# Moving weight loads and one context product in an eight-core decoder kernel

## The chip, the cores and the metric

The kernel runs on the eight cores of one Trainium2 chip. Each core runs the same program on its own copy of the inputs, and no core waits for another. Each core has a matrix engine (TensorE, PE in the profile, with its weight loads shown as PEld), a vector engine (VectorE, DVE), an activation engine (ScalarE, ACT), a general engine (GpSimd, POOL) and an engine that here issues all transfers (SyncE, SP), beside 16 DMA engines. The metric is the time in microseconds of the slowest core; of several runs the median counts.

## The reference

A decoder of four layers runs on eight sequences of 56 tokens of width 128. Every layer adds three parts to the running x: a self-mixing part, a cross attention to a context of 1500 rows, and a feed-forward part. The change lies in the cross attention and the feed-forward part of layer 0:

```python
x = x + L0_attn(layernorm(x))
x = x + L0_xattn(layernorm(x), ctx)      # 8 heads of 16, rotary positions
x = x + L0_ffn(layernorm(x))             # attention of 16 heads of 64, then 8 experts
x = x + L1_attn(layernorm(x))
x = x + L1_xattn(layernorm(x), ctx, ctx) # (q ctx^T) ctx, softmax over width
...
# L0_xattn
q, k, v = rope(x @ Wq.T), rope(ctx @ Wk.T), ctx @ Wv.T
out = softmax(q k^T, per head) @ v @ Wout.T
# L0_ffn
q, k, v = l2norm(h @ Wq) * q_scale, l2norm(h @ Wk) * k_scale, h @ Wv
out = causal_softmax(10 q k^T) @ v @ Wo
moe = sum over 8 experts of gate_e * (gelu(h' @ w1_e + b1_e) @ w2_e + b2_e)
```

## The kernel before

Every core holds all eight sequences, called slots 0 to 7, with its own sequence as slot 0, and computes layer 0 and layer 1 for all of them. Order between the engines is written out by hand with semaphores: each engine runs its own list of instructions in order and waits for counts.

The layer-0 cross attention (`x0_pe`, `x0_act`, `x0_dve`, `x0_pool`, `x0_sp`) works in steps b = -1 to 8. Step b computes the scores and the products with the values of slot b, finds the maxima of slot b + 1's scores, and prepares the keys of slot b + 3. Within a step, 13 places are filled by a plan in text (`X0_PLAN`); step -1, the head, has a plan of its own (`X0_HEAD`) with `HEAD_MAXIMA`, the number of maxima in each of its places. A letter and a number name one piece of work, done by every engine that has a part in it: T splits a third of the transposed context into a high and a low half (ScalarE, then GpSimd), K and R project it to keys and rotated keys (TensorE, then VectorE), H splits the keys, V projects values, G forms a quarter of the context product and N copies it out, DG and SH turn the maxima into shifts and spread them by a matmul, F finishes a slot, and Q in the head rotates (Q0) and splits (Q1) the queries of slots 2 to 7. The product called G here is ctx^T ctx of a slot, 12 matmuls in four pieces of three (each shows as two instructions in the profile); layer 1's cross attention uses it. Slot 2's product was issued outside the plan, in `x0_pe`, two pieces ahead of the query rows and two behind them.

Before step -1, `x0_pe` normalizes x, projects all queries, waits until VectorE has split those of slots 0 and 1 (`x0_split` 2), and spreads them to the rows of the stacked heads (`QUERY_ROWS`). ScalarE copies these out, and the maxima of slot 0 can begin. `keep_clock(n, times)` issues products whose results nobody reads into bank n.

All transfers stand in one list on SP. A slot's keys are written to memory (`keep_keys`) and read back in another layout (`stack_keys`, three transfers); `load_ctx` fetches a slot's context, 125 partitions of 6 KB, into a buffer that the next slot's load overwrites, and waits for the earlier slot's product (`g_ready`). The weights of the layer-0 feed-forward part lie in `WB`: columns 0 to 3071 the projections of queries, keys and values, then the output projection `wo`, then the experts' `w1` and `w2` of 4096 columns each; one column is 512 bytes. `WIDE_LOADS` says at the end of which step which columns are fetched, to which place and with which semaphore. The last 4500 columns serve as the third buffer of the context's halves and of the keys until slot 5 is done.

GpSimd splits the projections into halves in steps 5 to 7 (`split_proj`, lines 1059 to 1065). ScalarE begins to split the experts' weights in the layer-0 feed-forward attention, two pieces for each slot (`split_expert_act`, line 1116), and GpSimd finishes them (lines 1123 and 1124). A split of ScalarE waits for `big0_in`, which counts 16 for each of three transfers. `x_is(n)` waits for the end of the n-th part: 1 is the start of the layer-0 cross attention, 2 its end.

Of the kernel before, what the change touches and what calls it, by code (L numbers as in the profile page):

```python
# [16 lines left out]
B, S, D = 8, 56, 128  # L17
# [73 lines left out]

X0_HEAD = "T0 T1 T2|N0||K0 R0|H0|K1 R1|H1|K2 R2|Q0|DG0|SH0|Q1|H2"
HEAD_MAXIMA = (0, 2, 2, 2, 1, 1, 1, 1, 2, 0, 0, 0, 0)

# [48 lines left out]
def build(nc, small, big0, big1, ctx, ctxt, mrow, mcol, rope, pads, out, scratch):  # L143
# [5 lines left out]
    with es:  # L149
# [5 lines left out]
        def sem(name):  # L155

            if name not in made:
                made[name] = es.enter_context(nc.semaphore(name))
            return made[name]
# [619 lines left out]
        def stack_keys(sp, slot):  # L779
# [8 lines left out]
        WIDE_LOADS = {  # L788
            0: (0, BAT["wo"], 0, "proj_in"),
            1: (BAT["w1"], THIRD_CTXT, BAT["w1"], "big0_in"),  # L790
            6: (THIRD_CTXT, NBIG, THIRD_CTXT, "big0_in"),
            8: (BAT["wo"], BAT["w1"], 0, "big0_in"),
        }
        BIG1_PARTS = [(1024, 4096), (4096, 6144), (6144, 8192), (8192, 10240), (10240, NBIG)]

        def x0_sp(sp):
# [10 lines left out]
            def step(b, has_d, has_c, has_b):  # L807
                if b == -1:
                    load_ctxt(sp, 3)
                    sp.wait_ge(sem("x0_split"), 4)  # L810
                    sp.dma_start(qscr[:, :, 2 * S:T], QH[:, :, 2 * S:T]).then_inc(sem("scratch_out"), 16)
                    sp.wait_ge(sem("scratch_out"), 16 * 2)
                if has_b:
                    if 0 <= b < B - 4:
                        load_ctxt(sp, b + 4)
                    keep_keys(sp, b + 3)

                    need(sp, "s_ready", (b + 1) * KJ)
                    need(sp, "m_ready", 12 if b < 0 else 0)
                    stack_queries(b + 3)  # L820
                    stack_keys(sp, b + 3)
                if b in (-1, 3):
                    load_ctx(sp, 3 if b < 0 else 4)
                if b == 5:
                    load_late(sp, 5)
                if b in (6, 7):
                    load_late(sp, b)
                if b in WIDE_LOADS:
                    load_wide(sp, b)
# [6 lines left out]
        def x0_pe(pe):  # L836
# [5 lines left out]
            read = {0: ("x0_split", 2), 1: ("q_stacked", 2), 2: ("q_stacked", 2), 5: ("x0_split", 1), 7: ("g_copied", 2)}  # L842
            for c in (0, 1):
                prep_pe(pe, "G", 2, c, 7, read)
            pe.wait_ge(sem("rest_in"), 16)
# [7 lines left out]
            last.then_inc(sem("x0_ends"), 1)  # L853
            for c in (2, 3):
                prep_pe(pe, "G", 2, c, 7, read)

# [252 lines left out]
        def split_expert_act(act, i):  # L1109

            act.wait_ge(sem("big0_in"), 48)
            if i >= 4:
# [161 lines left out]
        def l0f_pe(pe):  # L1274
# [74 lines left out]
            pe.wait_ge(sem("l0f_oc"), B)  # L1349
            pe.wait_ge(sem("big0_in"), 48)  # L1350
            for g in range(8):
# [981 lines left out]
        def load_wide(sp, b):  # L2333

            first, end, place, signal = WIDE_LOADS[b]
            if b < 1:
                sp.wait_ge(*x_is(1))
            if place == 0 and first:

                sp.wait_ge(sem("proj_split"), 6)  # L2340
            if end == NBIG:

                sp.wait_ge(sem("s_ready"), b * KJ)
            sp.dma_start(WB[:, place:place + end - first], big0[:, first:end]).then_inc(sem(signal), 16)

        @block.sync
        def _(sp):
# [20 lines left out]
            stack_keys(sp, 0)  # L2368
            keep_keys(sp, 1)
            load_ctx(sp, 2)  # L2370
            stack_keys(sp, 1)
            x0_sp(sp)

            sp.wait_ge(*x_is(2))
            sp.wait_ge(sem("late_g"), 1)
# [238 lines left out]
```

## Time and profile before

| | |
|---|---|
| time, median of 3 runs | 641.81 us (640.86 to 642.43) |
| profiled execution, time | 644.69 us |
| its span, slowest core (core 1) | 642.9 us |
| spans of the eight cores | 623.6 to 642.9 us |
| TensorE busy | 560.9 us (87%) |
| VectorE, ScalarE, GpSimd busy | 346.0, 333.1, 206.8 us |
| moved by DMA | 52.97 MB, mean 82 GB/s |
| chain that ended last | TensorE 50%, VectorE 24%, ScalarE 9%, DMA 7%, issue 5%, GpSimd 5% |

The profile is of one execution on the slowest core, and its times start at that core's first instruction. All matmuls are recorded under the helper's line 256, so they are told apart by operands and shape: `R 125x128` is the context product, `QH 128x112` the query rows, `KS,QS 96x500` a maximum's scores, `QS,KS 97x112` a step's scores, `DG,SEL` the matmul that spreads the shifts, `IDH` a filler. On VectorE line 1021 finds a maximum.

### The profile page before, as it was taken

Reading aid. Unit: us, or ns where it says so; the run is one execution under the profiler, and the core shown is the slowest. Engines: PE = TensorE matmul, PEld = TensorE weight load, DVE = VectorE, ACT = ScalarE, POOL = GpSimd, SP = SyncE. Lnnn points to the kernel's source line nnn. Section 1 sums busy time; section 2 is a strip of 40 time slices with the busy share of each in tenths; the row PEclk is TensorE's granted clock in tenths of the full one; section 3 lists DMA queues with packets and bytes.
Section 4 is the critical chain, followed back from the end, with each engine's and each line's share of the span. In section 5 each row is a group of like instructions: output and inputs, shape, how many; then the busy total and the mean of one; then the engine's idle time right before and its main releaser. Section 6 shows DMA issues by size and latency. Waiting matters only on the chain.

```text
span 642.9 us, 14147 instructions; the slowest of 8 cores (623.6 to 642.9 us)
## 1 busy us (share of the span) xinstructions
PE 560.9 (87%) x5983; PEld 367.0 (57%) x5983; DVE 346.0 (54%) x672; ACT 333.1 (52%) x630; POOL 206.8 (32%) x168
## 2 busy tenths in 40 slices
PE   4979888578999999999979888997779889999897
PEld 2335665334666567677447554444657677566566
DVE  1488432176666775612477623664564563653563
ACT  2122444024645655564967625996437465277373
POOL 1593322053644557800209990000035710000000
PEclk8587789775999999999999876999899998899998
DMA  8610145515488653851000010001711615200000
GB/s 259 208 45 2 49 88 155 93 49 141 139 240 256 168 139 126 203 160 55 8 2 3 1 34 0 2 2 47 313 49 49 80 21 71 30 2 2 2 2 3
DMA packets 14244, 52.97 MB, mean 82 GB/s; under 512 B 4444, under 2 KB 4700, under 8 KB 12902
## 3 DMA queue, kind: packets, MB, share of 16 engines
q1 hardware_dynamic: 14182, 52.07, 30.3%
q8 instruction: 47, 0.77, 0.5%
q14 instruction: 15, 0.12, 0.1%
HBM read 44.18 MB, written 7.89 MB: 81 GB/s over the span
## 4 chain that ended last, share of the span: by engine, by line
PE 50%; DVE 24%; ACT 9%; DMA 7%; issue 5%; POOL 5%; SPq 0%; DVEq 0%; ACTq 0%; POOLq 0%
PE PS L256 49%; DMA R<-ctx 5%; DVE MX L1021 4%; DVE KS L704 2%; DVE MX L2156 2%; POOL WB L1123 2%; DMA W<-small 2%; POOL WB L1124 2%; ACT R L1374 1%; ACT R L1382 1%; DVE PX L534 1%; ACT RS L320 1%; DVE DG L1043 1%; ACT KS L1180 1%; DVE Z L555 1%
## 5 line engine op out<-in xcount | busy, mean ns | idle before, releaser
L1021 DVE TENSOR_REDUCE MX<-PS 128x1 f32<-128x500 f32 x96 | 60.3, 673 | 31.7 <-PE PS L256 31.2
L256 PE MATMUL PS<-IDH 128*128 128x256 f16 x504 | 69.6, 282 | 0.0
L256 PEld LDWEIGHTS PS<-IDH 128*128 128x128 f16 x504 | 50.1, 104 | 12.0 <-issue 3.0
L714 POOL TENSOR_TENSOR KS<-KS 128x500 f32<-128x500 f32 x24 | 29.8, 1240 | 81.1 <-DVE KS L704 81.1
L256 PEld LDWEIGHTS PS<-QS,KS 97*125 97x125 f16 (+1 forms) x480 | 45.3, 144 | 14.5 <-issue 3.5
L256 PE MATMUL PS<-QS,KS 97*125 97x112 f16 (+1 forms) x480 | 49.7, 228 | 0.7 <-ACT QS L960 0.7
L256 PE MATMUL PS<-KS,QS 96*128 96x500 f16 (+1 forms) x120 | 46.2, 416 | 4.5 <-DVE MX L1021 2.1
L256 PE MATMUL PS<-QS,WB 128*128 128x448 f16 (+1 forms) x240 | 46.4, 311 | 0.0
L1861 POOL TENSOR_SCALAR WB<-WB 128x512 f32<-128x512 f32 x8 | 12.6, 1579 | 101.5 <-ACT DG L1849 80.4
L256 PE MATMUL PS<-KS 56*64 56x56 f32 (+3 forms) x616 | 31.4, 237 | 9.5 <-DVE KS L1695 2.3
L256 PE MATMUL PS<-R 125*128 125x128 f32 (+2 forms) x202 | 32.6, 313 | 7.4 <-DMA R<-ctx 7.1
L256 PEld LDWEIGHTS PS<-KS 64*64 64x64 f32 (+3 forms) x616 | 28.9, 150 | 16.7 <-ACT KS L1405 5.0
L704 DVE TENSOR_TENSOR KS<-PS,KS 128x500 f32<-128x500 f32 x48 | 30.4, 669 | 13.7 <-PE PS L256 13.6
L256 PEld LDWEIGHTS PS<-R 125*128 125x128 f32 (+2 forms) x202 | 28.9, 218 | 13.3 <-issue 12.0
L256 PEld LDWEIGHTS PS<-QS,WB 128*128 128x128 f16 (+1 forms) x240 | 22.9, 116 | 20.5 <-issue 9.3
L2156 DVE TENSOR_REDUCE MX<-PS 128x1 f32<-128x500 f32 x48 | 30.3, 673 | 7.8 <-PE PS L256 7.6
L1123 POOL TENSOR_SCALAR WB<-WB 128x512 f32<-128x512 f32 x16 | 24.9, 1558 | 27.0 <-ACT WB L1116 27.0
L256 PE MATMUL PS<-R,WSO 128*128 128x500 f16 x126 | 33.2, 393 | 0.2 <-DVE R L1561 0.2
L693 ACT ACTIVATE R<-KS 128x500 f16<-128x500 f32 x24 | 14.9, 620 | 33.8 <-POOL KS L714 33.8
L717 POOL TENSOR_TENSOR R<-KS,R 128x500 f16<-128x500 f32 x24 | 27.1, 1139 | 9.3 <-ACT R L693 8.8
L1202 DVE TENSOR_TENSOR KS<-KS 128x448 f16<-128x448 f32 x32 | 19.4, 623 | 18.4 <-ACT KS L1180 18.4
L312 ACT ACTIVATE SQ<-PS 128x224 f32<-128x224 f32 (+1 forms) x27 | 8.6, 321 | 35.7 <-PE PS L256 35.5
(374 smaller groups left out, 1196.7 us busy)
## 6 DMA issues: line engine op xcount, KB each, us to landing
KS<-k_halves SPq DMA_DIRECT2D x26, 375.0 KB, 6.8
k_halves<-R SPq DMA_DIRECT2D x10, 750.0 KB, 3.9
R<-ctxt SPq DMA_DIRECT2D x9, 750.0 KB, 13.1
R<-ctx SPq DMA_DIRECT2D x8, 750.0 KB
WB<-big SPq DMA_DIRECT2D x4, 1024.0 KB, 13.7
WB<-big SPq DMA_DIRECT2D x2, 1536.0 KB, 9.9
W<-small SPq DMA_DIRECT2D x1, 2280.5 KB, 11.7
WB<-k_halves SPq DMA_DIRECT2D x6, 375.0 KB, 5.5
```

The lines of the kernel that those rows point to most:

```text
L256: return PE.matmul(out_, l, r, start=start, stop=stop, skip_group_check=skip)
L312: A.activation(part(name, SQ, h), centred(name, h), ACT.Square).then_inc(sem("square_ready"), 1)
L693: A.activation(KHL[:, 0, cut], KT[:, c, 0, :], ACT.Copy).then_inc(sem("k_high"), 1)
L704: V.tensor_tensor(KT[:, c, r, :], PS[:, n, 0:500], ROPE_K[:, r * SK + c * 500:r * SK + (c + 1) * 500], ALU.mult).then_inc(sem("k_free"), 1)
L714: G.tensor_tensor(KT[:, c, 0, :], KT[:, c, 0, :], KT[:, c, 1, :], ALU.add).then_inc(sem("k_whole"), 1)
L717: G.tensor_tensor(KHL[:, 1, cut], KT[:, c, 0, :], KHL[:, 0, cut], ALU.subtract).then_inc(sem("k_split"), 1)
L1021: V.tensor_reduce(MX[:, u1, c:c + 1], PS[:, MAX_BANKS[c % len(MAX_BANKS)], 0:500], AX.X, ALU.max).then_inc(sem("m_done"), 1)
L1123: link(pool, "pool_chain", G.tensor_scalar(raw, raw, SPLIT_GAIN, None, ALU.mult))
L1124: G.tensor_tensor(halves[:, 1], raw, halves[:, 0], ALU.subtract).then_inc(sem("proj_split"), 1)
L1202: V.tensor_tensor(HH[:, m % 4, 1, :], HW[:, m % 4, :], HH[:, m % 4, 0, :], ALU.subtract).then_inc(sem("l0f_low"), 1)
L1861: link(pool, "pool_chain", G.tensor_scalar(raw, raw, SPLIT_GAIN, None, ALU.mult))
L2156: V.tensor_reduce(MX[:, o, c:c + 1], PS[:, OWN_MAX_BANKS[c % 3], 0:500], AX.X, ALU.max).then_inc(sem("own_max"), 1)
```

## The change

The experts' weights `w1` and `w2` are fetched in one transfer after the end of the layer-0 cross attention (a new entry 9, issued behind the steps), where they were fetched in two parts in steps 1 and 6; `big0_in` so counts two transfers. The projections are fetched in step 4, where it was step 0. In the preamble slot 1's keys are read back before slot 2's context is fetched, where it was after. The four pieces of slot 2's context product move from around the query rows into the head's plan, behind Q0, after all of slot 0's maxima; fillers (six and four products) stand in their old places, and N0, the copy, moves from the head's second place to the place of DG0. The head gets one place more.

```diff
--- before.py
+++ after.py
@@ -89,8 +89,8 @@
 
 X0_PLAN = "G0|G1 T0|G2 T1|G3 T2|N0||K0 R0|DG0 K1|R1 SH0 V0|K2 R2 H0|V1 H1|V2 F0 H2|"
 
-X0_HEAD = "T0 T1 T2|N0||K0 R0|H0|K1 R1|H1|K2 R2|Q0|DG0|SH0|Q1|H2"
-HEAD_MAXIMA = (0, 2, 2, 2, 1, 1, 1, 1, 2, 0, 0, 0, 0)
+X0_HEAD = "T0 T1 T2|||K0 R0|H0|K1 R1|H1|K2 R2|Q0|G0 G1 G2 G3|DG0 N0|SH0|Q1|H2"
+HEAD_MAXIMA = (0, 2, 2, 2, 1, 1, 1, 1, 2, 0, 0, 0, 0, 0)
 
 X0_BANKS = {"F0": 2, "K0": 7, "R0": 2, "K1": 7, "R1": 1, "K2": 1, "R2": 2, "G0": 7,
             "G1": 7, "G2": 7, "G3": 7, "V0": 7, "V1": 1, "V2": 7, "SH0": 2}
@@ -786,10 +786,9 @@
 
 
         WIDE_LOADS = {
-            0: (0, BAT["wo"], 0, "proj_in"),
-            1: (BAT["w1"], THIRD_CTXT, BAT["w1"], "big0_in"),
-            6: (THIRD_CTXT, NBIG, THIRD_CTXT, "big0_in"),
+            4: (0, BAT["wo"], 0, "proj_in"),
             8: (BAT["wo"], BAT["w1"], 0, "big0_in"),
+            9: (BAT["w1"], NBIG, BAT["w1"], "big0_in"),
         }
         BIG1_PARTS = [(1024, 4096), (4096, 6144), (6144, 8192), (8192, 10240), (10240, NBIG)]
 
@@ -825,7 +824,7 @@
                     load_late(sp, 5)
                 if b in (6, 7):
                     load_late(sp, b)
-                if b in WIDE_LOADS:
+                if b in WIDE_LOADS and b <= B:
                     load_wide(sp, b)
 
             steps0(step)
@@ -840,8 +839,7 @@
                 mm(PS[:, QUERY_BANKS[n][0], cols], w("l0x_q"), Y[:, cols]).then_inc(sem("x0_ends"), 1)
                 mm(PS[:, QUERY_BANKS[n][1], cols], w("l0x_qr"), Y[:, cols]).then_inc(sem("x0_ends"), 1)
             read = {0: ("x0_split", 2), 1: ("q_stacked", 2), 2: ("q_stacked", 2), 5: ("x0_split", 1), 7: ("g_copied", 2)}
-            for c in (0, 1):
-                prep_pe(pe, "G", 2, c, 7, read)
+            keep_clock(5, 6)
             pe.wait_ge(sem("rest_in"), 16)
             pe.wait_ge(sem("x0_split"), 2)
             for g in range(G0):
@@ -851,8 +849,7 @@
                         last = mm(PS[r0:r1, 1 + g // 2, at_:at_ + 2 * S], QUERY_ROWS[:, rows_ + r0:rows_ + r1],
                                   QH[:, x, 0:2 * S])
             last.then_inc(sem("x0_ends"), 1)
-            for c in (2, 3):
-                prep_pe(pe, "G", 2, c, 7, read)
+            keep_clock(5, 4)
 
             def step(b, has_d, has_c, has_b):
                 u, u1 = b % 2, (b + 1) % 2
@@ -1108,7 +1105,7 @@
 
         def split_expert_act(act, i):
 
-            act.wait_ge(sem("big0_in"), 48)
+            act.wait_ge(sem("big0_in"), 32)
             if i >= 4:
                 act.wait_ge(sem("proj_split"), 6 + i - 3)
             else:
@@ -1347,7 +1344,7 @@
                                   PT[:, b % 2, g * 128 + 64 * h:g * 128 + 64 * h + S])
                 last.then_inc(sem("l0f_o"), 1)
             pe.wait_ge(sem("l0f_oc"), B)
-            pe.wait_ge(sem("big0_in"), 48)
+            pe.wait_ge(sem("big0_in"), 32)
             for g in range(8):
                 last = mm(bank(2), WB[:, g * 128:(g + 1) * 128], OA[:, g, :], g == 0, g == 7)
             last.then_inc(sem("l0f_proj"), 1)
@@ -2333,14 +2330,12 @@
         def load_wide(sp, b):
 
             first, end, place, signal = WIDE_LOADS[b]
-            if b < 1:
-                sp.wait_ge(*x_is(1))
             if place == 0 and first:
 
                 sp.wait_ge(sem("proj_split"), 6)
             if end == NBIG:
 
-                sp.wait_ge(sem("s_ready"), b * KJ)
+                sp.wait_ge(*x_is(2))
             sp.dma_start(WB[:, place:place + end - first], big0[:, first:end]).then_inc(sem(signal), 16)
 
         @block.sync
@@ -2367,11 +2362,11 @@
             sp.wait_ge(sem("scratch_out"), 16)
             stack_keys(sp, 0)
             keep_keys(sp, 1)
+            stack_keys(sp, 1)
             load_ctx(sp, 2)
-            stack_keys(sp, 1)
             x0_sp(sp)
 
-            sp.wait_ge(*x_is(2))
+            load_wide(sp, 9)
             sp.wait_ge(sem("late_g"), 1)
             sp.dma_start(CXO, ctxt[0]).then_inc(sem("own_ctx_in"), 16)
```

## Rows read from the trace of the kernel before

**Rows 1.** Spans and mean granted clock of each core.

```profile
core 1: 642.9 us, clock 0.907
...
core 7: 640.4 us, clock 0.911
```

**Rows 2.** The page's 40 slices: granted clock of TensorE in tenths.

```profile
PEclk8587789775999999999999876999899998899998
```

**Rows 3.** Timeline of TensorE, core 1: start, us, what, count, [idle before it].

```profile
101.78 2.92 PE L256 MATMUL PS<-R 125*128 125x128 f32 x24 [0.67 <-DMA R<-ctx]
...
106.39 0.82 PE L256 MATMUL PS<-IDH 128*128 128x256 f16 x6
...
114.19 1.84 PE L256 MATMUL PS<-Y,W 128*128 128x112 f32 x8 [0.26 <-DVE Y L348]
122.43 2.90 PE L256 MATMUL PS<-R 125*128 125x128 f32 x12 [6.40 <-DMA R<-ctx]
125.26 3.59 PE L256 MATMUL PS<-QH,W 128*64 128x112 f16 x16
...
146.50 0.38 PE L256 MATMUL PS<-DG,SEL 128*128 128x512 f16 x1 [3.86 <-DVE DG L1043]
147.55 0.68 PE L256 MATMUL PS<-QS,KS 97*125 97x112 f16 x4 [0.68 <-ACT QS L960]
...
164.10 0.38 PE L256 MATMUL PS<-DG,SEL 128*128 128x512 f16 x1 [0.16 <-DVE DG L1043]
```

**Rows 4.** The same timeline on core 7.

```profile
120.93 2.90 PE L256 MATMUL PS<-R 125*128 125x128 f32 x12 [7.62 <-DMA R<-ctx]
```

**Rows 5.** Windows, core 1: length, busy by engine, granted clock, DMA share, GB/s.

```profile
107.00:108.00 1.00, 0.21 (x2) 0.00 (x0) 0.75 (x3) 0.98 (x4) 0.00 (x0) 1.00 0.34 115
122.50:132.00 9.50, 9.50 (x42) 7.21 (x42) 0.00 (x0) 2.75 (x6) 1.50 (x2) 0.50 0.04 10
132.00:147.00 15.00, 9.64 (x31) 3.01 (x29) 13.53 (x24) 1.35 (x4) 7.70 (x7) 0.83 0.17 53
147.00:162.00 15.00, 14.45 (x147) 8.53 (x148) 9.61 (x17) 6.82 (x13) 4.53 (x4) 0.54 0.69 170
```

**Rows 6.** Timeline of VectorE, core 1.

```profile
115.82 0.27 DVE L1006 TENSOR_TENSOR QH<-Z,QH 128x112 f16<-128x112 f32 x1
132.17 4.01 DVE L1021 TENSOR_REDUCE MX<-PS 128x1 f32<-128x500 f32 x6 [16.07 <-PE PS L256]
```

**Rows 7.** Timeline of ScalarE, core 1.

```profile
128.95 0.97 ACT L948 ACTIVATE QS<-PS 96x448 f16<-96x448 f32 x2 [15.33 <-PE PS L256]
```

**Rows 8.** Timeline of SP's DMA issues, core 1.

```profile
111.25 1.25 SPq L783 DMA_DIRECT2D KS<-k_halves  x3
...
254.42 1.37 SPq L783 DMA_DIRECT2D KS<-k_halves  x3
```

**Rows 9.** The chain that ended last: start us, us, what.

```profile
104.73 17.57 DMA R<-ctx
```

**Rows 10.** Timeline of TensorE, core 1, step 1 of the cross attention.

```profile
170.01 0.39 PE L256 MATMUL PS<-QS,KS 97*125 97x112 f16 x4
...
182.50 0.38 PE L256 MATMUL PS<-DG,SEL 128*128 128x512 f16 x1 [0.18 <-DVE DG L1043]
```

**Rows 11.** DMA issues, 155 to 400 us: what, count, KB, us to landing.

```profile
WB<-big SPq DMA_DIRECT2D x1, 1536.0 KB, 11.7
```

**Rows 12.** Timeline of GpSimd, core 1: first and last instruction of the six splits.

```profile
250.13 1.49 POOL L1063 TENSOR_SCALAR WB<-WB 128x512 f32<-128x512 f32 x1
...
269.81 1.16 POOL L1065 TENSOR_TENSOR WB<-WB 128x512 f16<-128x512 f32 x1
```

**Rows 13.** Timeline of TensorE, core 1: the first projection of the feed-forward stage.

```profile
302.03 1.87 PE L256 MATMUL PS<-QS,WB 128*128 128x448 f16 x9
```

**Rows 14.** Timeline of VectorE, core 1: the end of the cross attention.

```profile
294.13 0.62 DVE L1053 TENSOR_TENSOR W<-W,PS 128x448 f32<-128x448 f32 x1 [1.29 <-PE PS L256]
```

**Rows 15.** Timeline of ScalarE, core 1: the first split of the experts' weights.

```profile
337.46 1.14 ACT L1116 ACTIVATE WB<-WB 128x512 f16<-128x512 f32 x2
```

## The prediction

> **What bounds the kernel now.** I read the spans of the cores first [rows 1]: core 1 is the slowest with 642.9 us, core 7 follows 2.5 us behind it. Nothing in the kernel joins the cores, so the time is that of one core, and I work on core 1. Next the page's row of the granted clock [rows 2]: it stands at 9 (90% or more) in the 11th to 20th of the 40 slices, which hold most of the layer-0 cross attention, but at 7, 7 and 5 in the 8th to 10th, about 113 to 161 us. Something there stops TensorE. The timeline of TensorE shows where [rows 3]: the query projections end at 114.19 + 1.84 = 116.03, and then TensorE sits still for 6.40 us, until the context of slot 2 lands at 122.43. It next stands 3.86 us ahead of the matmul that spreads the shifts (146.50), this time behind VectorE. Core 7 waits even longer for the context, 7.62 us [rows 4]. After each of these holes the clock is at its lower level: the windows show 0.50 (1.2 GHz) from 122.5 to 132 and 0.54 from 147 to 162 [rows 5]. From 161 on the steps of the cross attention follow one another at full clock with no transfer in the way.
>
> **The context product of slot 2.** All times are those of the trace of before, so what comes later shifts as a whole. Before, half of it stands ahead of the query rows and half behind them, at the half clock: 2.90 us for six of its twelve products, the same again for the rest, and 3.59 us for the query rows between [rows 3]. After, the twelve stand behind the keys of slot 2 and slot 0's maxima, and six and four filler products take the old places.
>
> What the maxima wait for then: VectorE has split the queries of slots 0 and 1 at 115.82 + 0.27 = 116.09, but its first maximum starts only at 132.17 [rows 6]. This is 16.1 us in which VectorE is idle, and the head's sequence hangs on it. Rebuilt for the new order at the higher clock: TensorE is free at 116.03; six fillers take 0.82 us (the six in [rows 3]) and end at 116.85; the query rows take 1.80 (half of 3.59) and end at 118.65; ScalarE copies slot 0's queries 0.1 later, in half of the 0.97 us that two copies take [rows 7], to 119.25; the four fillers (0.55) end before that; a matmul of this width takes 0.38 (the spreading one, [rows 3]). The first maximum starts at about 119.8, so **12.4 us** are gained. At the lower clock the same chain is 1.64 + 3.59 + 0.1 + 0.5, then the rest of the fillers (they need 1.10) and 0.6 for the matmul: 123.0, a gain of 9.2. I take the higher clock, since both low windows follow a hole [rows 3, 5] and this hole is gone.
>
> From the first maximum to the matmul that spreads the shifts VectorE has work for 13.53 of the 15 us [rows 5]; I leave this stretch as long as it is. At most its 1.5 us of idle time could go.
>
> The product in its new place: the hole of 3.86 us ahead of the spreading matmul [rows 3] takes it. Twenty-four matmuls of this kind took 2.92 us at the higher clock (101.78), so it costs nothing; at the lower clock 2 x 2.90 = 5.80, that is 1.9 more than the hole. Its landing: the load now stands on SP behind slot 1's key loads, which were issued at 111.25 and took 1.25 to issue [rows 8]. So the load leaves at 112.5 at the latest. Before, it took 17.57 us from its issue at 104.73 to its landing [rows 9]. The same again is 130.1; TensorE arrives at 146.50 - 3.86 - 12.4 = 130.2. No wait, but no room either by this bound. The slot's keys, written out just before it, no longer share the queue with the load, so slot 1's key loads leave earlier than 111.25 and the load with them: I take no wait.
>
> The window at 107 shows how the load moves: the DMA engines are busy to 0.34 and carry 115 GB/s [rows 5]. The Trainium skill, "DMA: Bandwidth & Descriptors", section "Why a DMA increments its semaphore by 16 and not by 1", says that a transfer uses the largest number of engines, 16 at most, that divides its outer dimension: for these 125 partitions 5 of 16, or 0.31, and the trace agrees with 0.34. By the rate per engine on that page (27 GiB/s) I estimate 5.3 us for the load alone, so that it would land near 118 and leave 12 us of room; by the row's 17.57 us there is none. The sum is the same by both, and the rule takes chance away from the third rival.
>
> **The clock in step 0.** Step 0 runs from 147.55 to the spreading matmul at 164.10, 16.55 us at a mean clock of 0.54 [rows 3, 5]. The same slots of step 1, with two more value products in them, take 170.01 to 182.50, 12.49 us, in slices whose clock is at 9 or more [rows 2, 10]. If the product fills the hole ahead of step 0 and the clock stays, step 0 gains **4.1 us**; if the clock still falls, nothing. I take the gain, as both holes are then filled with matmuls.
>
> **The weights.** The projections' 1536 KB go from step 0 to step 4, behind the key loads of slot 7, issued from 254.42 on and through at 255.8 [rows 8]. In step 0 the same load, also between a step's key loads and one 750 KB load, took 11.7 us to land [rows 11]. So it lands at 267.5. GpSimd's six splits, which ran from 250.13 to 270.97 [rows 12], then end at 288.3. TensorE wants them at 302.03 [rows 13]: 13.7 us of cover, which each us that the load is late eats; behind it the next one costs a us. ScalarE and VectorE don't wait for these splits, and GpSimd has no other work in steps 5 to 8. Slot 5's context, now queued behind this load, is used only in the last step. On SP the load of the output weights now waits for the splits until 288.3 (before: 271), and the experts' load behind it waits for the end of the cross attention anyway.
>
> The experts' 4096 KB now start when that end is reached, at 294.13 + 0.62 = 294.75 [rows 14], instead of in steps 1 and 6. ScalarE wants them for its first split at 337.46 [rows 15], 42.7 us later. From the slowest of the nearest rows, 1536 KB in 11.7 us among other loads, 4.7 MB (with the output weights) take 35 us. That is hidden by 7.7 us; alone on the queue it should be well below. The context of the own slot is queued behind it; its user is GpSimd, which then waits for ScalarE's same split at 337.46, so the cover is the same. The removed loads of steps 0, 1 and 6 free the queue there, but no step waits for a transfer, so I count nothing.
>
> **Sum.** 12.4 + 4.1 = 16.5 us off core 1. The profiled execution took 644.69 us, 1.8 more than its span, and would take 628.2. The median of the runs shown is 641.81, 2.9 below the profiled one; the same 16.5 off gives **625.3**. Core 7 has the longer wait, so I expect it to stay behind core 1.
>
> **The rivals.**
> 1. The clock falls again ahead of step 0, because the head keeps TensorE only partly busy. Then only 12.4 us are gained: 629.4. For it: the clock of 0.83 in the head, with holes in it [rows 5]. Chance 0.18.
> 2. The clock is low from the query rows on and stays so to the end of step 0: 9.2 - 1.9 = 7.3 us gained, 634.5. Against it: TensorE is idle nowhere for long after 116. Chance 0.09.
> 3. The context of slot 2 is late in its new place too. The wait moves from the query rows to the spreading matmul. From 17.6 us after the issue at 112.5 on each us costs one; four more cost 4, and the clock of step 0 with them (4.1): 633.4. Chance 0.06.
> 4. Slower than before: the experts' weights land after 337.46. All eight cores ask for 4.7 MB at nearly the same time, and ScalarE stops in the middle of the layer-0 attention of the feed-forward stage, with its copies of the values and of the transposed weights queued behind the wait, so TensorE and VectorE stop too. It costs from 42.7 us on, that is below 110 GB/s, and ends above the time before only from 59 us on, below 80 GB/s; at 70 GB/s the load takes 67 us, 24.7 are waited and the time is 650. The 134 GB/s of the load in step 0 speak against it. Chance 0.04.
> 5. The change doesn't do what it says: the maxima wait for something else that ends with the old context wait, as slot 0's keys, whose landing no row shows. Then the time is 641.8. Against it: they were fetched ahead of the load that TensorE waits for, on the same queue. Chance 0.03.
>
> **How the numbers follow.** Forecast 0.60, rivals 0.18, 0.09, 0.06, 0.04, 0.03. About 0.3% is what a measurement of this kernel can tell from no change, and only rival 5 falls within it, so faster 0.93, same 0.03, slower 0.04. The range takes in the forecast, rivals 1 and 3 (0.84). Its upper end is 634.0; its lower end is the forecast less the 1.5 us of idle time in the head and 0.3% of measurement: 622.0.
>
> **What would show it.** Right: no wait of TensorE for the context ahead of the query rows; VectorE's first maximum about 3.7 us after the split queries instead of 16.1; the twelve products inside the gap before the spreading matmul; 1.00 in step 0 and some 12.5 us for its slots; GpSimd's splits ending 14 us ahead of the first projection; no wait of ScalarE's expert split for a transfer. Wrong: a wait for the context at the new place, a clock of 0.5 in step 0, or a stop of ScalarE at the experts' first split.

## The result and the profile after

The changed kernel takes 639.26 us (median of 20 runs) against 643.89 us for the kernel before on the same chip (20 runs): a ratio of 0.994, with a 95% interval of 0.991 to 0.997. It is faster by 0.6%, some 4 us; the forecast was 16.5 us. The profiled execution took 639.62 us. In some executions two or four cores hold a granted clock of 0.81 through most of the cross attention; the ratios leave disturbed executions out, and the table below leaves out such cores.

The spans of three cores and the page's row of the granted clock (rows 1 and 2 have those of before):

```profile
core 1: 626.3 us, clock 0.930
core 2: 637.6 us, clock 0.919
...
core 7: 637.6 us, clock 0.924
```

```profile
PEclk9988788779999998599999686998999998899998
```

Core 1, the slowest before, went from 642.9 to 626.3 us. Core 2 and core 7 are now the slowest, with 637.6. The clock row is that of core 2, where before it was core 1's: the 7, 7, 5 of before in the 8th to 10th slice is now 7, 7, 9, and there is a new 5 in the 17th slice, from about 255 us on, where before stood a 9.

To see all cores at once I cut each core's cross attention at events of the timelines: the split of slots 0 and 1's queries, the first maximum, and the spreading matmuls (`DG,SEL`), which stand once per step. "Wait" runs from the split to the first maximum, "head" from there to the first spreading matmul, then the steps from one spreading matmul to the next, and "tail" from the seventh step's to the end of the cross attention. Means over the cores, in us:

```
kernel                         wait  head  step0 step1 2to5  step6 tail  sum    largest sum
before                         13.2  13.8  17.3  18.8  77.5  15.4  19.5  175.5  178.7
after                           4.3  14.3  16.7  19.5  77.8  19.0  18.8  170.5  174.9
```

The wait shrank by 8.9 us in the mean. Against that stand +0.5 in the head, +0.6 in step 1, +0.3 in steps 2 to 5 and +3.6 in step 6; step 0 gave only 0.5 and the tail 0.7. The largest sum of a core fell by 3.8 us, close to the measured gain. Where these come from is in five views.

Core 1's own 16.6 us look like the forecast of 16.5, but that is chance: only 10.4 of them lie between the split and the end of the cross attention (178.7 to 168.2). The split itself came 4.9 us earlier in this execution (111.2 for 116.1; on core 7 it came 1.2 later), and the stretch behind the cross attention was 1.3 us shorter.

**The wait and the head.** TensorE's timeline on core 1, beside [rows 3], and VectorE's, beside [rows 6]:

```profile
109.31 1.84 PE L256 MATMUL PS<-Y,W 128*128 128x112 f32 x8 [0.23 <-DVE Y L348]
...
111.74 2.63 PE L256 MATMUL PS<-QH,W 128*64 128x112 f16 x16
...
125.50 2.84 PE L256 MATMUL PS<-R 125*128 125x128 f32 x24
129.30 0.38 PE L256 MATMUL PS<-DG,SEL 128*128 128x512 f16 x1 [0.95 <-DVE DG L1040]
130.35 0.44 PE L256 MATMUL PS<-QS,KS 97*125 97x112 f16 x4 [0.68 <-ACT QS L957]
...
146.05 0.38 PE L256 MATMUL PS<-DG,SEL 128*128 128x512 f16 x1 [0.16 <-DVE DG L1040]
```

```profile
110.95 0.27 DVE L1003 TENSOR_TENSOR QH<-Z,QH 128x112 f16<-128x112 f32 x1
115.49 3.02 DVE L1018 TENSOR_REDUCE MX<-PS 128x1 f32<-128x500 f32 x5 [4.27 <-PE PS L256]
```

No wait for the context is left ahead of the query rows (111.74) nor ahead of the moved product (125.50), which takes 2.84 us inside the old hole of 3.86. The first maximum comes 4.27 us behind the split, where it came 16.08 us behind it.

**Step 0.** Windows of core 1: length, busy time by engine (TensorE, its weight loads, VectorE, ScalarE, GpSimd, with the number of instructions), granted clock, DMA share, GB/s, beside [rows 5]:

```profile
118.00:124.00 6.00, 5.63 (x18) 2.15 (x19) 5.14 (x9) 0.62 (x1) 3.45 (x4) 0.72 0.43 134
...
129.50:134.00 4.50, 3.28 (x19) 1.77 (x19) 3.63 (x8) 3.80 (x8) 2.98 (x3) 0.82 0.14 42
134.00:145.00 11.00, 11.00 (x152) 6.79 (x150) 7.24 (x12) 3.18 (x6) 2.35 (x3) 0.61 0.81 188
```

The clock still falls, once in the head and again in step 0: TensorE was busy 3.28 of the 4.5 us from 129.5 on, with the wait of 0.68 us seen above in them and the one of 0.95 just ahead, and then runs at a mean of 0.61 for 11 us.

**Step 1.** ScalarE on core 5, and TensorE behind it:

```profile
158.27 0.62 ACT L685 ACTIVATE R<-R 128x500 f16<-128x500 f32 x1 [2.76 <-DMA R<-ctxt]
```

```profile
159.37 0.67 PE L256 MATMUL PS<-QS,KS 97*125 97x112 f16 x4 [1.94 <-ACT SQ L962]
```

This is new on five cores (0.45 to 2.76 us; before, no core has it in step 1): ScalarE's copy of slot 4's transposed context stands in ScalarE's order ahead of the exponentials, and waits for its load. On core 5 the clock falls behind it, and its step 1 takes 24.1 us instead of 18.4.

**Step 6.** TensorE on core 2, then windows of the same core:

```profile
248.85 0.37 PE L256 MATMUL PS<-SQ,VA 125*17 125x56 f32 x10
250.93 0.29 PE L256 MATMUL PS<-SQ,VA 125*17 125x56 f32 x6 [1.71 <-issue]
...
253.24 0.68 PE L256 MATMUL PS<-QS,KS 97*125 97x112 f16 x4
```

```profile
228.00:247.50 19.50, 18.51 (x353) 14.12 (x354) 10.51 (x19) 10.65 (x23) 5.39 (x5) 1.00 0.54 150
247.50:251.00 3.50, 1.79 (x48) 1.48 (x48) 0.00 (x0) 1.94 (x4) 0.00 (x0) 1.00 0.93 379
251.00:268.50 17.50, 17.15 (x219) 11.72 (x220) 9.96 (x17) 4.95 (x9) 13.95 (x13) 0.50 0.33 135
```

Sixteen value products, which wait for nothing among themselves, are torn apart after the tenth: TensorE stands for 1.71 us, put down to "issue", that is, to no semaphore. All eight cores stop at this very instruction, core 6 for 0.48 us, the others for 0.99 to 2.38. At that time the DMA engines are busy to 0.93. On cores 2, 3 and 7 the clock then falls to 0.50 (1.2 GHz), here for 17 us, and step 6 takes 22.0 to 22.7 us instead of 15.2 to 16.1.

Such stops are not new, only their place is. In the kernel before, all eight cores stop in step 7, in the tail, for 0.60 to 1.12 us, also inside a group of sixteen value products and put down to "issue" (core 1):

```profile
278.35 0.36 PE L256 MATMUL PS<-XC,VA 125*17 125x56 f32 x10 [0.88 <-issue]
```

In the changed kernel no stop of 0.45 us or more put down to "issue" is left in the tail, which fits the tail's gain.

**The weights.** GpSimd's first and last split instruction on core 1, the first projection, and two kinds of DMA issue from 140 us on (count, KB each, us to landing), beside [rows 11 to 13]:

```profile
252.51 1.49 POOL L1060 TENSOR_SCALAR WB<-WB 128x512 f32<-128x512 f32 x1 [18.70 <-DMA WB<-big]
...
271.66 1.16 POOL L1062 TENSOR_TENSOR WB<-WB 128x512 f16<-128x512 f32 x1
```

```profile
286.73 1.87 PE L256 MATMUL PS<-QS,WB 128*128 128x448 f16 x9
```

```profile
WB<-big SPq DMA_DIRECT2D x1, 4096.0 KB, 15.0
...
WB<-big SPq DMA_DIRECT2D x1, 1536.0 KB, 12.8
```

The splits end at 272.82, 13.9 us ahead of the first projection. The experts' 4 MB land within 15.0 us, and ScalarE's splits of them wait for no transfer; the stretch behind the cross attention is 0.5 us shorter than before in the mean. As consumers of data, the moved loads cost nothing.

### The profile page after: what moved, and what is told of

It is laid out like the page before. It is cut to its first block, busy times and chain, and to the rows that moved or that the text cites. A ratio compares the mean times of both kernels' runs of the same rounds, so it can differ in the third digit from the quotient of the medians.

```text
span 637.6 us, 14165 instructions; the slowest of 8 cores (616.1 to 637.6 us)
## 1 busy us (share of the span) xinstructions
PE 563.7 (88%) x5993; PEld 370.4 (58%) x5993; DVE 346.4 (54%) x672; ACT 333.8 (52%) x630; POOL 207.1 (32%) x168
## 4 chain that ended last, share of the span: by engine, by line
PE 46%; DVE 21%; DMA 10%; ACT 10%; issue 6%; POOL 5%; SPq 1%; ACTq 0%; DVEq 0%; POOLq 0%
PE PS L256 45%; DMA R<-ctx 4%; DMA R<-ctxt 2%; DVE MX L1018 2%; POOL WB L1120 2%; DVE MX L2153 2%; DMA W<-small 2%; DVE KS L704 2%; POOL WB L1121 2%; DMA k_halves<-R 1%; ACT R L1371 1%; ACT R L1379 1%; ACT RS L320 1%; DVE PX L534 1%; DVE PX L549 1%
## 5 line engine op out<-in xcount | busy, mean ns | idle before, releaser
L256 PE MATMUL PS<-IDH 128*128 128x256 f16 x514 | 72.1, 285 | 0.0
L256 PEld LDWEIGHTS PS<-IDH 128*128 128x128 f16 x514 | 51.5, 105 | 12.9 <-issue 3.7
L256 PEld LDWEIGHTS PS<-QS,KS 97*125 97x125 f16 (+1 forms) x480 | 47.3, 150 | 16.3 <-issue 4.4
L256 PE MATMUL PS<-QS,KS 97*125 97x112 f16 (+1 forms) x480 | 51.9, 235 | 1.2 <-ACT QS L957 0.7
L256 PE MATMUL PS<-KS,QS 96*128 96x500 f16 (+1 forms) x120 | 47.6, 435 | 4.7 <-DVE MX L1018 2.3
L704 DVE TENSOR_TENSOR KS<-PS,KS 128x500 f32<-128x500 f32 x48 | 30.3, 669 | 13.8 <-PE PS L256 13.7
L2153 DVE TENSOR_REDUCE MX<-PS 128x1 f32<-128x500 f32 x48 | 30.3, 672 | 7.8 <-PE PS L256 7.6
L256 PE MATMUL PS<-R 125*128 125x128 f32 (+2 forms) x202 | 29.7, 294 | 0.7 <-DVE AO L1031 0.4
L256 PEld LDWEIGHTS PS<-R 125*128 125x128 f32 (+2 forms) x202 | 26.4, 201 | 6.6 <-issue 5.2
```

Source lines behind the costliest of these rows:

```text
L256: return PE.matmul(out_, l, r, start=start, stop=stop, skip_group_check=skip)
L704: V.tensor_tensor(KT[:, c, r, :], PS[:, n, 0:500], ROPE_K[:, r * SK + c * 500:r * SK + (c + 1) * 500], ALU.mult).then_inc(sem("k_free"), 1)
L2153: V.tensor_reduce(MX[:, o, c:c + 1], PS[:, OWN_MAX_BANKS[c % 3], 0:500], AX.X, ALU.max).then_inc(sem("own_max"), 1)
```

## The experiments

The theory after the first look, A: the 8.9 us were gained, and were lost again to things that the moved loads and the faster head set off. The rival, B, differs from case to case and stands in each expectation. The table has the stages of all kernels, and ratios to the kernel before on the same chip where the runs gave one:

```
kernel                         wait  head  step0 step1 2to5  step6 tail  sum    largest sum  ratio
context alone                   4.3  14.2  16.7  19.2  78.6  15.5  21.4  169.9  179.2        -
weights alone                  13.5  14.1  17.1  19.1  77.5  16.4  18.4  176.1  179.8        1.010 (1.002-1.018)
projections in step 2           4.3  14.1  17.2  18.4  77.9  15.4  18.4  165.6  166.7        0.986 (0.981-0.991)
projections in pieces           4.3  14.4  16.3  20.1  78.7  17.6  18.9  170.2  175.1        0.992 (0.986-0.999)
change again                    4.3  14.3  17.1  19.4  77.9  18.7  18.9  170.5  174.9        0.990 (0.985-0.994)
transposed context first        4.3  14.2  17.0  18.4  78.0  20.3  19.6  171.9  174.7        -
step 2 and context first        4.3  14.6  17.0  18.4  78.0  15.5  18.4  166.2  167.4        0.975 (0.969-0.982)
the same and fillers            4.3  12.9  13.7  18.4  78.7  15.2  18.4  161.6  165.4        0.979 (0.969-0.989)
fillers alone                   4.3  13.2  13.7  24.5  77.8  15.5  18.4  167.3  169.9        -
second transfer in step 4       4.3  14.4  16.9  18.4  77.8  16.9  18.4  167.1  168.2        -
step 1, context first, fillers  4.3  12.9  13.8  18.4  78.5  15.3  18.4  161.7  163.6        0.984 (0.976-0.992)
step 2, first, fillers again    4.3  13.4  13.2  18.4  80.2  15.2  18.4  163.1  167.9        0.985 (0.977-0.993)
```

### The two halves of the change

The new head with the three old loads (in the changed kernel, with the old load function and its waits):

```diff
-            4: (0, BAT["wo"], 0, "proj_in"),
+            0: (0, BAT["wo"], 0, "proj_in"),
+            1: (BAT["w1"], THIRD_CTXT, BAT["w1"], "big0_in"),
+            6: (THIRD_CTXT, NBIG, THIRD_CTXT, "big0_in"),
             8: (BAT["wo"], BAT["w1"], 0, "big0_in"),
-            9: (BAT["w1"], NBIG, BAT["w1"], "big0_in"),
```

> The head's new order alone; the three wide loads stay in steps 0, 1 and 6 as before. Theory A (the weights' move gave back what the head gained): the stretch from the query split to the first maximum is about 4.3 us on all cores instead of 13.2 in the mean, step 6 stays at about 15.4 us with no hole in the middle of a group of 16 value matmuls, and the kernel takes about 8 us less than before, 635 to 637 us. Theory B (the head's gain is lost in the steps behind it, whatever the weights do): no better than the whole change, 639 us or more. Theory A is false if the time is above 638.5.

And the reverse, the new loads in the kernel before:

> The three wide loads moved as in the change (projections 1536 KB in step 4, experts 4 MB behind the last step), the head as before. Theory A: the hole in the middle of a value group in step 6 (0.5 to 2.7 us, put down to issue) is there, step 6 takes 22 us on some cores against 15.4, and the kernel is 1 to 4 us slower than before, 645 to 648 us. Theory B: the move costs nothing, 643 to 644 us, and step 6 stays at 15.4 to 16 us. The last stretch behind the cross attention is within 1 us of before in both.

With the context alone the wait is 4.3 us on every core and step 6 is back at 15.5, as theory A has it, though core 6 still stops for 0.83 us between the same ten and six products. But the tail is 21.4 us in the mean: TensorE still stops in step 7, as in the kernel before, now ahead of a step's scores, for 1.12 to 1.71 us on all eight cores, on three of them put down to "issue" (TensorE on core 0; then a window of that core):

```profile
265.02 0.57 PE L256 MATMUL PS<-QS,KS 97*125 97x112 f16 x4 [1.71 <-issue]
```

```profile
268.00:292.00 24.00, 24.00 (x348) 19.16 (x349) 3.34 (x9) 9.33 (x16) 0.00 (x0) 0.51 0.12 47
```

That core's tail takes 30.3 us at half the clock, and its sum, 179.2, is no better than before; the others' tails take 19.5 to 21.5 us. No ratio came out; the time of 635 to 637 that I expected was not reached in any run (642.25 was the fastest). By the sign that the expectation set, a time above 638.5, theory A is not borne out here; only the wait and step 6 speak for it.

With the weights alone, all eight cores stop in step 6 in the middle of a group of twelve (core 2):

```profile
257.21 0.39 PE L256 MATMUL PS<-WSO,R 128*125 128x128 f16 x3
258.81 0.68 PE L256 MATMUL PS<-WSO,R 128*125 128x128 f16 x9 [1.21 <-issue]
```

Here the holes are 0.63 to 1.21 us, the clock holds, and step 6 costs 1.0 us, not the 22-us steps that I expected. The ratio is 1.010, but the stages show only 0.6 us of it, and the profiled execution, at 643.74 us, is below the median of the kernel before on that chip (647.8): that the move costs 1% is not shown. It brings nothing by itself, and the tail's 1.1 us (19.5 to 18.4) is about what step 6 pays: the stop has moved from step 7 to step 6.

### Where the projections' load stands

```diff
-            4: (0, BAT["wo"], 0, "proj_in"),
+            2: (0, BAT["wo"], 0, "proj_in"),
```

> The whole change, but the projections' 1536 KB is issued at the end of step 2 instead of step 4. Theory A (TensorE's next 16-KB block of instructions comes over the same DMA engines and stands behind the load's packets): the hole leaves step 6, which goes back to about 15.5 us, and a hole put down to issue, at another place in the middle of a group, turns up within 13 us behind the load's issue, in step 2 or 3; the time is 635 to 638 us, by how the clock takes the new hole. Theory B (the hole belongs to that place of the program, or to GpSimd's splits of the projections, which stay in steps 5 and 6): the hole and the 22-us step 6 stay and the time is that of the whole change, 639 us.

Six pieces over the steps (GpSimd's splits then wait for all six):

```diff
-            4: (0, BAT["wo"], 0, "proj_in"),
...
+                if 0 <= b <= 4:
+                    for n in ((0,), (1,), (2,), (3,), (4, 5))[b]:
+                        sp.dma_start(WB[:, n * 512:(n + 1) * 512], big0[:, n * 512:(n + 1) * 512]).then_inc(sem("proj_in"), 16)
```

> The whole change, but the projections' 1536 KB is cut into six loads of 256 KB, issued at the ends of steps 0, 1, 2, 3, 4 and 4. Theory A (instruction blocks queue behind a long load): a piece is through in 2 to 3 us, so no hole of more than 0.4 us put down to issue is left in steps 1 to 6, step 6 is 15.4 to 16 us on all cores, and the time is 635 to 636.5 us. Theory B (place of the program or GpSimd's splits): the hole stays in step 6 and the time is 639 us.

In step 2 the load does no harm: step 6 takes 15.2 to 15.7 us on all cores and the sixteen products stand together (core 4):

```profile
244.76 0.39 PE L256 MATMUL PS<-SQ,VA 125*17 125x56 f32 x16
```

No other place in the cross attention has a hole over 0.5 us put down to "issue" either, on any core of this run, so half of the expectation fell: I had thought that the hole would only move. In later runs with the load in step 2 it does, on some cores: step 2 then has such a hole, of 1.05 us on core 3 of the kernel with step 2 and context first, and of 0.81 to 1.36 us on two and three cores of the two runs with fillers. The kernel takes 0.986 of before.

In pieces the hole stays (0.58 to 1.43 us on seven cores, core 6 here), although only 512 KB are left in step 4, and on that core the clock falls behind it:

```profile
243.76 0.37 PE L256 MATMUL PS<-SQ,VA 125*17 125x56 f32 x10
245.56 0.29 PE L256 MATMUL PS<-SQ,VA 125*17 125x56 f32 x6 [1.43 <-issue]
```

```profile
246.00:262.00 16.00, 16.00 (x212) 10.93 (x210) 9.54 (x17) 4.94 (x9) 15.23 (x15) 0.50 0.31 122
```

That spoke against theory A's size, and left two causes: traffic, or GpSimd's splits of the same weights.

### Traffic alone

The load in step 2, slot 4's transposed context first (below), and in step 4 a second transfer of the same size, of experts' columns to the place that the experts' load writes again after the cross attention (that load waits for it):

```diff
+                if b == 4:
+                    again = slice(BAT["w1"], BAT["w1"] + BAT["wo"])
+                    sp.dma_start(WB[:, again], big0[:, again]).then_inc(sem("mask_in"), 16)
```

> Projections in step 2, transposed context first, no fillers; and a second transfer of 1536 KB at the end of step 4, of experts' columns to the place that the experts' load writes again later, for which nothing waits in the cross attention. TensorE's program is that of the change, instruction for instruction. Theory A (traffic alone delays TensorE's next block of instructions): the hole is back in step 6 on most cores, at the same instruction, with 6 of the 16 matmuls left behind it, 0.7 to 2.4 us put down to issue, and step 6 is 16.7 to 22.5 us. Rival B (it was the projections' GpSimd splits or the wait for them): no hole, step 6 15.2 to 15.7 us.

SP's issue of the second transfer and TensorE on core 1:

```profile
244.40 0.43 SPq L831 DMA_DIRECT2D WB<-big  x1
```

```profile
251.38 0.37 PE L256 MATMUL PS<-SQ,VA 125*17 125x56 f32 x10
253.74 0.29 PE L256 MATMUL PS<-SQ,VA 125*17 125x56 f32 x6 [1.98 <-issue]
```

The hole is back on all eight cores, 0.53 to 1.98 us, at the same instruction with the same ten and six, and without the second transfer it was on none. Nothing in the cross attention waits for that transfer, and GpSimd's splits work on what came in step 2. Traffic in step 4 is enough in this program. The clock fell behind it on one core only, where step 6 took 18.8 us; the mean is 16.9 against 15.5.

### Step 1's wait

```diff
-                if b in (-1, 3):
-                    load_ctx(sp, 3 if b < 0 else 4)
+                if b == 3:
+                    load_ctx(sp, 4)
...
                     if 0 <= b < B - 4:
                         load_ctxt(sp, b + 4)
+                    if b == 0:
+                        load_ctx(sp, 3)
```

> The whole change, but slot 4's transposed context is issued ahead of slot 3's context (125 partitions, a third of the DMA engines), not behind it. Theory A (step 0's gain turns into a wait in step 1, because the transposed context stands in the queue behind the slow context): ScalarE's wait of 0.9 to 3.7 us for it in step 1 goes below 0.5 us, step 1 is 18.4 us on all cores that run at the full clock and none takes 24 us, and the kernel takes 1 to 3 us less than the change. Rival B (it lands late behind slot 2's keys anyway): the wait keeps 1 us or more and the time is that of the change within 1 us. Step 6 keeps its hole in both.

The changed kernel itself was run again on the same chip:

> The changed kernel itself, on the chip of the next three, so that they are compared with it there. Both theories: within 1% of before, 0.990 to 0.997 of its time; hole in the middle of a value group in step 6 on most cores; ScalarE's wait for slot 4's transposed context in step 1.

Both context loads are issued at the same moment as before, only in the other order (SP on core 0), and ScalarE finds the transposed one there:

```profile
143.31 1.68 SPq L723 DMA_DIRECT2D R<-ctxt  x1
145.03 0.33 SPq L728 DMA_DIRECT2D R<-ctx  x1
```

```profile
157.99 0.64 ACT L685 ACTIVATE R<-R 128x500 f16<-128x500 f32 x1
```

The wait is gone on all cores, and step 1 is 18.4 us on all cores of the table, where the change, run again beside it, had 23.95 on its worst. So the wait came from the place behind slot 3's context. It doesn't need the moved head: with the weights alone core 7 waits there for 2.21 us. The time itself didn't tell: step 6 kept its hole, and the clock fell there on three of the table's four cores.

This edit and the load in step 2 together:

> Both: projections in step 2 and slot 4's transposed context ahead of slot 3's context. Theory A (two separate losses, the hole in step 6 and the wait in step 1): the gains add, 3 us for step 6 and 1 to 3 us for step 1, so 4 to 6 us less than the change, 0.982 to 0.986 of before. Rival B (the clock falls in some step whatever is mended): no more than 1.5 us better than the better one of the two alone.

With both mended the ratio is 0.975 (0.969 to 0.982) beside 0.990 (0.985 to 0.994) for the change on the same chip, more than I expected from the sums (4 to 6 us). The mean sum fell by 4.3 us against the change, the largest one by 7.5: both losses struck some cores only, and the time is that of the worst core.

### Step 0's clock

The same with 13 filler products in the three waits of the head and of step 0 (and waits for the copies out of the bank that they write):

```diff
+                    if b < 0 and m == 2:
+                        pe.wait_ge(sem("g_copied"), 2)
+                        keep_clock(7, 4)
...
+                        if b < 0:
+                            keep_clock(n, 5)
                         pe.wait_ge(sem("dg_ready"), b + 2)
...
+                if b == 0:
+                    pe.wait_ge(sem("g_copied"), 3)
+                    keep_clock(7, 4)
```

> The same as the one before, and 13 matrix products without a use: four in the 0.56-us wait of the head's maxima, five in the 0.95-us wait ahead of the spreading product, four in the 0.68-us wait ahead of step 0's first scores. Theory A (the clock falls in the head and in step 0 because of these waits; each fall makes a stretch of some 14 us slow): the granted clock stays at its upper level from 115 to 145 us, step 0 takes 14 us or less on all cores instead of 16.7, and the kernel takes 2 to 4 us less than without them. Rival B (the step is bound by other engines, so the clock matters little, or what step 0 gains step 1 loses): steps 0 and 1 together change by less than 0.7 us, and so does the time.

TensorE and windows on core 1:

```profile
123.72 0.71 PE L256 MATMUL PS<-IDH 128*128 128x256 f16 x5
124.99 0.39 PE L256 MATMUL PS<-DG,SEL 128*128 128x512 f16 x1 [0.56 <-DVE DG L1050]
...
138.17 0.38 PE L256 MATMUL PS<-DG,SEL 128*128 128x512 f16 x1 [0.18 <-DVE DG L1050]
```

```profile
118.00:124.00 6.00, 5.16 (x37) 3.90 (x37) 5.79 (x12) 1.32 (x3) 4.54 (x5) 1.00 0.21 85
124.00:129.50 5.50, 3.97 (x28) 2.14 (x27) 4.94 (x9) 4.19 (x9) 3.16 (x4) 1.00 0.10 32
129.50:134.00 4.50, 4.30 (x104) 2.87 (x103) 3.95 (x7) 2.35 (x5) 1.64 (x2) 1.00 0.67 201
```

The clock stays at 1.00 and step 0 takes 13.2 us on seven of eight cores. So the small waits ahead of it are what let the clock fall. But the time is no better than without fillers (0.979 beside 0.975, with overlapping intervals), as rival B has it for the time, though not for the steps: the sum is 4.6 us shorter. The stretch behind the cross attention took 349.7 us in the mean instead of 345.3, with 356 on cores 2 and 3. From 450 to 500 us these two show a granted clock of 0.81, cores 0 and 4 one of 1.00, and without the two the mean is 347.5; whether the fillers have a part in what is left is open.

The fillers alone, in the change:

> The change with the 13 fillers alone: projections in step 4 and slot 4's transposed context behind slot 3's context, as in the change. Theory A (a faster step 0 only meets the late transposed context, so that the forecast's step-0 gain could not have stayed even at a high clock): step 0 is about 13.2 us instead of 16.7, ScalarE waits 2 us or more for the transposed context in step 1 on all cores, and step 1 is 20 to 25 us on most, so that steps 0 and 1 together stay within 1.5 us of the change (36.3 to 37.0 in the mean); step 6 keeps its hole. Rival B (the wait fits into the faster step): step 1 stays at 18.4 us and steps 0 and 1 together fall to 32.

ScalarE, TensorE and two windows of core 0:

```profile
156.10 0.62 ACT L685 ACTIVATE R<-R 128x500 f16<-128x500 f32 x1 [4.79 <-DMA R<-ctxt]
```

```profile
157.21 0.68 PE L256 MATMUL PS<-QS,KS 97*125 97x112 f16 x4 [3.97 <-ACT SQ L970]
```

```profile
152.00:156.00 4.00, 1.04 (x7) 0.36 (x5) 2.15 (x5) 0.00 (x0) 0.18 (x1) 0.97 0.70 268
156.00:168.00 12.00, 10.79 (x135) 6.66 (x135) 5.92 (x10) 5.11 (x10) 3.96 (x4) 0.58 0.74 175
```

Step 0 is 3 us faster, and ScalarE then meets the transposed context that much earlier: it waits 3.2 to 4.8 us on seven cores, the clock falls there, and step 1 takes 24.5 us in the mean. Steps 0 and 1 together take 38.1 us, 1.9 more than in the change. The expectation was wrong on step 6: there the hole is gone (15.5 us), with the projections still in step 4.

### The load in step 1

The kernel with the fillers, but with the load one step earlier; and, behind it, the kernel with the fillers once more:

```diff
-            2: (0, BAT["wo"], 0, "proj_in"),
+            1: (0, BAT["wo"], 0, "proj_in"),
```

> Fillers, transposed context first, and the projections' load in step 1 instead of step 2. Theory A (any place with two keys' steps behind it does, but the load meets another fetch): no hole in step 6, steps 0 and 6 at 13.2 and 15.2 us, step 2 near 20.9 instead of 21.0 to 23.6; time equal to that with the load in step 2 within 1 us, 0.975 to 0.985 of before. Rival B (the load in step 1 delays slot 5's transposed context or slot 3's keys): a wait for them in step 2 and 2 us or more lost.

> Projections in step 2, transposed context first, and the fillers, once more beside the others of this set: steps 0 and 6 at 13.2 and 15.2 us, cross attention from query split to its end 160 to 165 us; 0.975 to 0.985 of the time before.

The load does no harm in step 1 either; 0.984 and 0.985 are one time, and steps 0, 1 and 6 are as expected. In the second kernel core 3 lost 4.8 us in step 4. There ScalarE waits 2.15 us for a transposed context, TensorE stands 0.81 us behind it, and its products then run at the lower clock:

```profile
212.60 0.62 ACT L685 ACTIVATE R<-R 128x500 f16<-128x500 f32 x1 [2.15 <-DMA R<-ctxt]
```

That wait, of 0.4 to 2.5 us, is in step 4 of every run with the load in step 2, on four to eight cores, and on no core with the load in step 1. So the early place has a price too, at another load. What beats both kernels is settled (the load in an early step and the transposed context first); whether the fillers add to it is not.

## Why the prediction was wrong

**The wait.** Right in mechanism: the first maximum comes 4.27 us behind the split on core 1, forecast 3.7. The query rows took longer than the half of [rows 3] that I put in (2.63 us, not 1.80), so that core 1 gained 11.8 us and not 12.4. The mis-sized term is the 12.4 us as a gain of the kernel. "The time is that of one core, and I work on core 1" took the core with the longest such interval (16.08 us); the eight had 8.7 to 16.1 and the mean gain was 8.9. Cores 3 and 7, next in line, had 14.39 and 14.90 to lose.

**The product in the hole.** Right: 2.84 us, no wait for its load, and 0.95 us of the hole left.

**The clock in step 0.** Wrong: "I take the gain, as both holes are then filled with matmuls". The holes were filled in part. What was left, 0.95 and 0.68 us and the waits of the maxima, was enough for the clock to fall, and 4.1 us became 0.5 in the mean. This is rival 1, and the fillers show it. A high clock would not have helped by itself: the fillers alone turn step 0's 3 us into a wait in step 1.

**The weights.** Right as to who uses them: the load's landing (12.8 us for 11.7), the splits' cover (13.9 us for 13.7) and the experts' split without a wait. Wrong: "no step waits for a transfer, so I count nothing". It failed twice, and the trace of before could have warned of both. Its stops in step 7 are shown above; on core 3 it even has one of 1.96 us in step 1, which takes 21.9 us there instead of 18.4. And ScalarE waits for slot 5's transposed context in step 2, on seven of eight cores for 1.6 to 2.0 us (core 1), with no wait of TensorE behind it:

```profile
192.37 0.62 ACT L685 ACTIVATE WB<-R 128x500 f16<-128x500 f32 x1 [1.93 <-DMA R<-ctxt]
```

First, step 1 now waits for slot 4's transposed context on five cores, and exchanging two loads removes the wait. The Trainium skill, "DMA: Bandwidth & Descriptors", section "Queues, rings and completion order", says that each DMA engine takes the descriptors of one ring in order; the trace agrees, since the wait of up to 2.86 us (the change run again, core 4) vanished once the context that uses few engines stood behind.

Second, a transfer that nobody waits for stopped TensorE in step 6, at 3.6 us in the mean and 7 on the cores where the clock fell. What came late is most likely TensorE's own program. The page of core 2 (busy time, share and count of the engines; packets, MB and share of a queue):

```profile
PE 563.7 (88%) x5993; PEld 370.4 (58%) x5993; DVE 346.4 (54%) x672; ACT 333.8 (52%) x630; POOL 207.1 (32%) x168
...
q8 instruction: 47, 0.77, 0.5%
```

TensorE executed 5993 products and as many weight loads; 0.77 MB by 11986 is 64 bytes for each, so this queue may well carry its program. In the step's traffic (core 2, 248 to 249 us: packets, MB, share of 16 engines) one such packet stands among the load's:

```profile
q1 hardware_dynamic: 32, 0.39, 93.0%
q8 instruction: 1, 0.02, 6.9%
```

The torn groups fit a boundary between two such packets. The place is the same instruction on every core, and it moves with the program: with the ten fillers fewer of the weights alone it comes nine products later (three and nine instead of ten and six). And the distances fit. Where one core stops twice, the instructions between the two stops can be counted (core 7 of the kernel before, from the stop in step 6 to that in step 7):

```profile
261.10:275.50 14.40, 12.40 (x252) 8.67 (x252) 9.16 (x17) 7.46 (x14) 6.01 (x6) 1.00 0.90 222
```

That is 504 products and weight loads, 2 times 252. On core 0 of the kernel in pieces it is 1010, on its core 2 it is 2503, on core 3 of before 3756: 4, 10 and 15 times 250 to 253. If the 47 packets hold all 11986, one holds 255. The Trainium skill, "Advanced Engine Details and Errata", section "ISA Cache", states lines of 16 KB or 256 instructions; the packets here are 0.77 MB by 47, or 16 KB, and agree. Shown is that in the change's program a transfer in step 4 is enough for the hole on all eight cores. It is not the only way to it: without one, core 7 of the kernel before stops for 0.68 us at that boundary in step 6, and core 6 of the context alone for 0.83. That the packet is held up in the queues is argued from these rows; no run shows how long it stood there. Nor was it tried why 13 more products ahead of the boundary closed the hole in step 6 with the load still in step 4.

**The sum.** Of 16.5 us, 12.4 became 8.9 in the mean; 4.1 became 0.5; step 6 took back 3.6 and step 1, the head and steps 2 to 5 another 1.4, the tail gave 0.7: 5.0 us in the mean, 3.8 for the worst core. With the load in step 2 and the transposed context first the ratio of 0.975 is about the forecast's gain (16.5 of 641.81, or 2.6%), but not by its terms: the sums fell by 9.3 us in the mean and 11.3 for the worst core, and step 0 still takes 17.0 us.

## What to carry to other kernels

A load that nobody waits for is not free: here one brought a stop of TensorE, most likely because its own instructions came late, and a stop inside a group of independent products put down to "issue" is the sign to look for, in the trace of before too. A faster stage reaches the next stage's loads earlier, so go through every later load on the path and ask whether it still lands in time. With cores that run on their own, work out the gain on every core: the time is that of the core that then ends last.

## What was not expected of the hardware

A hole of 1.4 to 2.4 us cost far more than itself on some cores: behind it the granted clock was 0.50 for 17 us, and step 6 took 22.7 us instead of 15.2 on core 2. It did not always: behind a hole of 1.93 us core 1 kept step 6 to 17.4 us, at a granted clock of 1.00.
